# A graph-attention layer: the transposed input h made by ScalarE and VectorE and moved through HBM, instead of turned by TensorE

## The diff under test

ScalarE makes h with one activation (scale, bias and ReLU) at the start of its step; VectorE turns it in 32x32 squares ahead of the scores; four writes put it into HBM, and ScalarE issues the read that brings it back in the middle of its next step. ScalarE rounds what came back a step later, and GpSimd takes the rest. The first six graphs keep the transposes of TensorE. GpSimd makes the bias of that activation (`shift`) and no longer makes the rows of h after the sixth graph. The banks of PSUM that the transposes had are left out of the rotation, the statistics run one graph further ahead, and h_rows has 4 places.

```diff
-EVEN_USES = ["h_t", "qk0", "o", "qk1", "qk2", "v"]
-ODD_USES = ["av0", "av1", "h_t", "qk0", "o", "qk1", "qk2", "v"]
+EVEN_USES = ["qk0", "o", "qk1", "qk2", "v"]
+ODD_USES = ["av0", "av1", "qk0", "o", "qk1", "qk2", "v"]
...
+H_BY_PE = 6
...
@@ SyncE
             def step(s):
+                if there(s + 6):
+                    put_h_aside(s + 6)
                 if there(s + 3):
                     load_adj(s + 3)
+                if there(s - 1):
+                    put_aside(s - 1)
                 if there(s - 5):
                     store(s - 5)
                 if there(s + 10):
                     load_x(s + 10)
-                if there(s - 1):
-                    put_aside(s - 1)
+            def put_h_aside(graph):
+                n = h_place(graph, ASIDE_RING)
+                sp.wait_ge(s_h_turned, graph - H_BY_PE + 1)
+                if graph - ASIDE_RING >= H_BY_PE:
+                    sp.wait_ge(s_h_moved[h_place(graph - ASIDE_RING, 2)], h_landed(graph - ASIDE_RING, 2))
+                places = h_aside[n].rearrange("(j a) (i f) -> i a j f", j=squares, i=squares)
+                for i in range(squares):
+                    sp.dma_start(places[i], h_turned[i * SQUARE:(i + 1) * SQUARE, h_place(graph, 2), :, :, :
+                                                     ].rearrange("a j t n -> a j (t n)")).then_inc(s_h_aside[n], DMA)
@@ GpSimd
+            def rest_of_h(graph):
+                pool.wait_ge(s_h_hi, graph + 1)
+                nc.gpsimd.tensor_tensor(h_part_squares(h_lo, graph), moved_squares(graph),
+                                        h_part_squares(h_hi, graph).bitcast(F32), ALU.subtract).then_inc(s_h_rest, 1)
             def step(s):
                 if there(s - 1):
                     normalise(s - 1)
-                if there(s + 6):
-                    scale_of_h(s + 6)
-                if there(s + 5):
-                    make_h(s + 5)
-                if there(s + 6):
-                    root_of_h(s + 6)
+                if there(s + 7):
+                    scale_of_h(s + 7)
+                    root_of_h(s + 7)
+                if there(s + 4) and s + 4 >= H_BY_PE:
+                    rest_of_h(s + 4)
                 if there(s - 2):
                     add_bo(s - 2)
+                if there(s + 7):
+                    shift_of_h(s + 7)
@@ TensorE
-                if there(s + 4):
-                    transpose_h(s)
+                if s + 4 < H_BY_PE:
+                    transpose_h(s + 4)
@@ ScalarE
+            def make_h(graph):
+                place = graph % RING
+                act.wait_ge(s_small, 4 * graph + 4)
...
+                nc.scalar.activation(h_rows[:, graph % H_RING, :], x_in[:, graph % X_RING, :], ACT.Relu,
+                                     scale=rstd[:, place, :], bias=shift[:, place, :]).then_inc(s_h, 1)
+            def fetch_h(graph):
+                n = h_place(graph, ASIDE_RING)
+                act.wait_ge(s_h_aside[n], squares * h_landed(graph, ASIDE_RING))
+                if graph - 2 >= H_BY_PE:
+                    act.wait_ge(s_h_rest, graph - 2 - H_BY_PE + 1)
+                act.dma_start(h_moved[:, h_place(graph, 2), :, :, :].rearrange("p i t n -> p (i t n)"),
+                             h_aside[n]).then_inc(s_h_moved[h_place(graph, 2)], DMA)
...
                 if there(s - 1):
                     exponentials(s - 1, (11,))
+                if s >= 0 and there(s + 6):
+                    make_h(s + 6)
...
                 if there(s + 4):
-                    round_h(s)
+                    round_h(s + 4)
                 if there(s):
                     exponentials(s, (0,))
...
                 if pair_ahead:
                     copy_qk(s, 1)
+                if s >= 0 and H_BY_PE <= s + 5 < graphs:
+                    fetch_h(s + 5)
@@ VectorE
+            def turn_h(graph):
+                dve.wait_ge(s_h, graph + 1)
...
+                nc.vector.transpose(
+                    h_turned[:, h_place(graph, 2), :, :, :].rearrange("p j t n -> p t j n"),
+                    h_rows[:, graph % H_RING, :].rearrange("p (t j n) -> p t j n", t=tiles, j=squares)
+                    ).then_inc(s_h_turned, 1)
...
                 if there(s - 1):
                     factors(s - 1)
-                if there(s + 7):
-                    mean(s + 7)
+                if there(s + 8):
+                    mean(s + 8)
+                if there(s + 6) and s >= 0:
+                    turn_h(s + 6)
                 if s % 2 and there(s - 5):
                     rest_of_o(s - 5)
                     rest_of_o(s - 4)
                 if there(s):
                     for j in range(quads):
                         bias_scores(s, j)
-                if there(s + 4):
-                    rest_of_h(s)
+                if 0 <= s and s + 4 < H_BY_PE:
+                    rest_of_h(s + 4)
                 if there(s - 1):
                     turn_squares(s - 1)
```

More of the change, by code:

```diff
@@ L17 @@
 X_RING = 12
+H_RING = 4
 V_RING = 8
@@ L26 @@
 BANKS = 4
-EVEN_USES = ["h_t", "qk0", "o", "qk1", "qk2", "v"]
-ODD_USES = ["av0", "av1", "h_t", "qk0", "o", "qk1", "qk2", "v"]
+EVEN_USES = ["qk0", "o", "qk1", "qk2", "v"]
+ODD_USES = ["av0", "av1", "qk0", "o", "qk1", "qk2", "v"]
 USES = [(0, name) for name in EVEN_USES] + [(1, name) for name in ODD_USES]
-AHEAD = {"av0": -5, "av1": -4, "h_t": 4, "o": -5, "v": 2}
+AHEAD = {"av0": -5, "av1": -4, "o": -5, "v": 2}
+H_BY_PE = 6
 BY_PE = 3
@@ L42 @@
 TURN, SCORE = "turn", "score"
-TILE_BANKS = {3: ((TURN, 2), (TURN, 0), (TURN, 0)), 2: ((SCORE, 0), (SCORE, 1), (SCORE, 2)),
+TILE_BANKS = {3: ((TURN, 0), (TURN, 2), (TURN, 2)), 2: ((SCORE, 0), (SCORE, 1), (SCORE, 2)),
               1: ((SCORE, 0), (SCORE, 1), (SCORE, 2))}
-AV_BANKS = {6: (TURN, 3), 5: (TURN, 1), 4: (SCORE, 3), 3: (TURN, 3), 2: (TURN, 1)}
-LAST_AV_BANKS = ((TURN, 3), (TURN, 2), (SCORE, 0))
-O_BANKS = {7: (TURN, 0), 6: (TURN, 2), 5: (TURN, 1), 4: (TURN, 2), 3: (TURN, 0), 2: (SCORE, 3), 1: (TURN, 0)}
+AV_BANKS = {6: (TURN, 1), 5: (TURN, 3), 4: (SCORE, 3), 3: (TURN, 1), 2: (TURN, 3)}
+LAST_AV_BANKS = ((TURN, 1), (TURN, 0), (SCORE, 0))
+O_BANKS = {7: (TURN, 2), 6: (TURN, 0), 5: (TURN, 3), 4: (TURN, 0), 3: (TURN, 2), 2: (SCORE, 3), 1: (TURN, 2)}
 EXP_ORDER = [t * 4 + j for half in (0, 2) for t in range(3) for j in (half, half + 1)]
@@ L107, in attention_layer @@
         rstd = sb("rstd", [RING, 1])
-        h_rows = sb("h_rows", [2, width])
+        shift = sb("shift", [RING, 1])
+        h_rows = sb("h_rows", [H_RING, width])
+        h_turned = sb("h_turned", [2, squares, tiles, SQUARE])
+        h_moved = sb("h_moved", [2, squares, tiles, SQUARE])
         h_hi = sb("h_hi", [2, tiles, PAIR, nodes], F32R)
@@ L131, in attention_layer @@
                  for n in range(ASIDE_RING)]
+        h_aside = [nc.dram_tensor(f"h_aside{n}", [128, width], F32, kind="Internal").ap()
+                   for n in range(ASIDE_RING)]
         ps_scores = [ctx.enter_context(nc.psum_tensor(f"ps_scores{j}", [128, 512], F32))
@@ L144, in attention_layer @@
         s_moved = [sem(f"s_moved{s}") for s in range(2)]
+        s_h_aside = [sem(f"s_h_aside{s}") for s in range(ASIDE_RING)]
+        s_h_moved = [sem(f"s_h_moved{s}") for s in range(2)]
         s_fetched_last = sem("s_fetched_last")
@@ L154, in attention_layer @@
         s_h_t = sem("s_h_t")
+        s_h_turned = sem("s_h_turned")
+        s_h_rest = sem("s_h_rest")
         s_qk = sem("s_qk")
@@ L192, in in_bank @@
         def in_bank(step, name):
-            if step < 0 and name == "h_t":
-                return ps_scores[step % quads]
             return ps_turn[turn(step, name) % BANKS]
@@ L220, in channels, with h_bank, h_landed, h_place @@
             return slice(c * 128, (c + 1) * 128) if n in "qk" else slice(0, width)
+        def h_bank(graph):
+            return ps_scores[graph] if graph < 4 else in_bank(graph - 4, "o")
+        def h_landed(graph, ring):
+            return DMA * ((graph - H_BY_PE) // ring + 1)
+        def h_place(graph, ring):
+            return (graph - H_BY_PE) % ring
+        def wait_for_h_lo(eng, graph):
+            if graph < H_BY_PE:
+                eng.wait_ge(s_h_lo, graph + 1)
+            else:
+                eng.wait_ge(s_h_rest, graph - H_BY_PE + 1)
+        def h_part(part, graph):
+            return part[:, graph // PAIR % 2, :, graph % PAIR, :]
+        def h_part_squares(part, graph):
+            return h_part(part, graph).rearrange("p t (i n) -> p t i n", i=squares)
+        def moved_squares(graph):
+            return h_moved[:, h_place(graph, 2), :, :, :].rearrange("p i t n -> p t i n")
         def av_bank(graph):
@@ L320, in root_of_h, with shift_of_h, make_first_h @@
                 place = graph % RING
-                pool.wait_ge(s_small, 3 * graph + 2)
+                pool.wait_ge(s_small, 4 * graph + 2)
                 nc.gpsimd.tensor_tensor(rstd[:, place, :], var_eps[:, place, :], minus_half[:],
```

(118 more changed lines are left out.)

## The computation

```python
h = jnp.maximum(_layernorm(x, axis=-1), 0.0)
q = (h @ Wq.T).reshape(B, N, 12, 32)
k = (h @ Wk.T).reshape(B, N, 12, 32)
v = (h @ Wv.T + bv).reshape(B, N, 12, 32)
a = jnp.einsum('bnhd,bmhd->bhnm', q, k) * 384 ** -0.5 + adj[:, None, :, :]
a = softmax(a)                      # rows that are all zero give zero
o = jnp.einsum('bhnm,bmhd->bnhd', a, v).reshape(B, N, 384)
out = x + o @ Wo.T + bo
```

## Baseline

| measured | value |
|---|---|
| median of 3 runs | 1115.52 us (1113.96 to 1116.38) |
| profiled execution | 1114.65 us, span 1112.8 us |
| TensorE (PE) busy | 1089.6 us, 98% |
| VectorE (DVE) busy | 1055.8 us, 95% |
| ScalarE (ACT) busy | 886.4 us, 80% |
| GpSimd (POOL) busy | 826.5 us, 74% |
| DMA | 260.56 MB, 234 GB/s |
| chain that ended last | PE 93%, ACT 3%, DVE 2% |

### One profiled run, no edit

How to read it: one execution, slowest core, us unless ns; L and a number is a source line. 1 busy time by engine, 2 the same in 40 slices (tenths; PEclk the granted TensorE clock), 3 DMA queues, 4 the chain that set the end, 5 groups by cost and what they waited for, 6 DMA issues and landing times.

```text
span 1112.8 us, 37846 instructions
## 1 busy us (share of the span) xinstructions
PE 1089.6 (98%) x12324; PEld 1023.4 (92%) x12324; DVE 1055.8 (95%) x4235; ACT 886.4 (80%) x3858; POOL 826.5 (74%) x1159
## 2 busy tenths in 40 slices
PE   6799999999999999999999999999999999999997
PEld 5789999999999999999999999999999999999996
DVE  5899999999999999999999999999999999999986
ACT  4888888887887887888788788788888878878875
POOL 5677777877877877877877777777778778778753
DMA  6377787787787777777877877877877877877763
GB/s 189 108 233 236 231 266 233 233 269 224 242 263 221 253 252 228 257 248 226 261 240 231 264 230 234 264 232 232 269 226 237 264 228 244 261 229 241 238 200 132
DMA packets 147379, 260.56 MB, mean 234 GB/s; under 512 B 16240, under 2 KB 131184, under 8 KB 147184
## 3 DMA queue, kind: packets, MB, share of 16 engines
q1 hardware_dynamic: 129328, 160.62, 45.0%
q10 hardware_dynamic: 17856, 97.53, 28.5%
HBM read 134.61 MB, written 123.47 MB: 232 GB/s over the span
## 4 chain that ended last, share of the span: by engine, by line
PE 93%; ACT 3%; DVE 2%; issue 1%; POOL 1%; DMA 0%; ACTq 0%; POOLq 0%
PE ps_turn L440 70%; PE ps_scores L491 10%; PE ps_turn L501 8%; PE ps_turn L453 5%; ACT probs L703 2%; DVE scores L861 1%; ACT qk_t L676 0%; POOL h_rows L329 0%; PE ps_scores L532 0%; DMA x_in<-in_x 0%; PE ps_turn L609 0%; PE ps_scores L453 0%; PE ps_scores L440 0%; POOL rstd L322 0%; DVE probs L923 0%
## 5 line engine op out<-in xcount | busy, mean ns | idle before, releaser
L703 ACT ACTIVATE probs<-scores,minus_max 128x128 f32<-128x128 f32 x1536 | 597.8, 394 | 108.0 <-DVE minus_max L861 108.0
L345 POOL TENSOR_TENSOR probs<-probs,factor 128x512 f32<-128x512 f32 x381 | 385.9, 1041 | 263.0 <-DVE factor L894 263.0
L861 DVE CUSTOM_DVE_ANT_0 scores<-ps_scores,adj_in 128x128 f32<-128x128 f32 x1536 | 334.5, 286 | 3.5 <-PE ps_scores L491 2.9
L703 ACT ACTIVATION_READ_ACCUMULATOR probs<-scores,minus_max 128x1 f32 x1536 | 295.1, 192 | 0.0
L879 DVE STREAM_TRANSPOSE turned<-probs 128x1536 f32<-128x1536 f32 x125 | 221.8, 1774 | 0.4 <-POOL probs L345 0.4
L870 DVE TENSOR_REDUCE max_abs<-scores 128x12 f32<-128x1536 f32 x128 | 221.7, 1732 | 0.0
L440 PE MATMUL ps_turn<-h_hi,w_k_hi 128*128 128x256 f32 x576 | 167.5, 291 | 4.8 <-DVE h_lo L848 3.2
L440 PE MATMUL ps_turn<-h_hi,w_q_hi 128*128 128x256 f32 x576 | 167.2, 290 | 4.7 <-DVE h_lo L848 4.7
L440 PE MATMUL ps_turn<-h_hi,w_q_lo 128*128 128x256 f32 x576 | 162.5, 282 | 0.0
L440 PE MATMUL ps_turn<-h_lo,w_q_hi 128*128 128x256 f32 x576 | 162.3, 282 | 0.0
L440 PE MATMUL ps_turn<-h_lo,w_k_hi 128*128 128x256 f32 x576 | 161.8, 281 | 0.0
(11 more groups left out here) (84 smaller groups left out, 2370.0 us busy)
## 6 DMA issues: line engine op xcount, KB each, us to landing
aside<-turned SPq DMA_DIRECT2D x500, 192.0 KB, 4.9
attn_t<-aside ACTq DMA_DIRECT2D x124, 768.0 KB, 5.8
x_in<-in_x SPq DMA_DIRECT2D x128, 192.0 KB, 6.5
out_rows_dram<-out_rows SPq DMA_DIRECT2D x128, 192.0 KB, 4.3
adj_in<-in_adj SPq DMA_DIRECT2D x128, 64.0 KB, 5.2
attn_t<-aside SPq DMA_DIRECT2D x1, 768.0 KB, 5.4
w_q<-in_L_gnn_Wq SPq DMA_DIRECT2D x1, 576.0 KB, 5.3
w_k<-in_L_gnn_Wk SPq DMA_DIRECT2D x1, 576.0 KB, 6.5
```

The source lines that it names most:

```text
L345: nc.gpsimd.tensor_tensor(probs[:, b, of, :], probs[:, b, of, :], factor[:, b, of].unsqueeze(2).to_broadcast([128, quads, nodes]), ALU.mul ...
L703: last = nc.scalar.activation(probs[:, b, h, :], scores[:, b, h // quads, h % quads, :], ACT.Exp, scale=-1.0, bias=minus_max[:, b, h // qu ...
L861: last = nc.vector.tensor_tensor_reduce(out=scores[:, graph % 2, t, j, :], in0=ps_scores[j][:, t * nodes:(t + 1) * nodes], in1=adj_in[:, p ...
```

## Forecast, written ahead of the run

The prediction took the VectorE-ScalarE loop as the bound, beside TensorE at 98%. About 0.7 us a pair over sixty-one pairs gave 42 us, about 1158 us; with a few microseconds allowed for the fetch it predicted 1161 us, range 1125 to 1192 us.

## On the chip

New time over old: 1.0318, so slower.

The changed kernel takes 1151.16 us (median of 4 runs, 1150.0 to 1152.01) against 1115.95 us for the kernel before beside it: 1.0318 times as long, 95% interval 1.0306 to 1.0330, or 35 us slower. The profiled execution took 1151.22 us, its span is 1149.4 us, and the granted TensorE clock was 0.997 (1.000 before).

The account below looks back on a forecast made before the run.

Parts of the forecast that it names:

- TensorE at 98% was not the only limit: Where the change acts, the loop of VectorE and ScalarE is as long a limit, with 0.20 us of slack a pair.
- The size, forecast as 0.7 us a pair and 42 us: Square transpose between reciprocal and scores: 0.44 us a step, 0.88 us a pair less 0.20 us slack; sixty-one pairs.
- ScalarE's new activation fills idle time and costs nothing: ScalarE's activation making h fills idle time before the scores, so it is not in the sum.
- a late return of h from HBM might add a few microseconds: ScalarE rounds h 5 to 6 us after issuing the read; a same-size load takes 6.5 us; a few microseconds allowed.
- The strongest way to a faster kernel: Loop finds room, TensorE truly limits: half its 67.8 us returns, about 1082 us; chance of faster by over 0.2%: 0.17.

## Looking back

### Why the prediction was right, and where a step of it missed

**The main cause.** VectorE's new square transpose of h, put ahead of the scores, lengthens a loop of VectorE and ScalarE that sets the length of a step: the reciprocal waits for the last exponential, the next scores stand behind the reciprocal on VectorE, and the first exponential waits for the scores. With such a transpose alone put into the kernel before, ahead of the scores, with most of the rest of h behind the scores left out in exchange and nothing of h moved through HBM, the kernel took 1149.3 us. The change took 1151.2 us, the kernel before 1116.0 us. The change puts two pieces of work into that loop, the transpose (560 ns) and, on ScalarE, an activation that makes h (0.60 us), which in part hide each other. The pair of steps read grew from 16.83 to 17.46 us. With the transpose behind the scores, the activation behind ScalarE's two roundings of o, and x loaded earlier (which by itself changed nothing: 1151.6 us), all else of the change kept, the kernel took 1113.3 us.

**That TensorE at 98% was not the only limit: right.** The Trainium skill, "Perfetto Trace Analysis" (Identifying the Most-Contended Engine), says to optimize the engine of the highest occupancy first; it does not take matmul busy time as a good measure for TensorE, and names the busy share of the weight loads as one to use instead. In the profile before, the weight loads were busy 92% of the span and VectorE 95%, so by these two shares VectorE came first, although TensorE's matmuls showed 98%. TensorE's relief gave nothing back in the changed kernel: TensorE came to wait 58.3 us for ScalarE's copies of q and k. VectorE's share does not tell where in its list added work costs time, though: with the transpose alone in the kernel before, VectorE was busy for 1054.7 us instead of 1055.8 us, and the kernel was 33 to 34 us slower.

**The size, forecast as 0.7 us a pair and 42 us: nearly right.** It was 0.63 us a pair. The even step grew by 0.41 us where 0.44 us had been forecast, a quarter of the time of the square transpose of the probabilities (1774 ns). The odd step grew by 0.22 us where 0.24 us had been forecast, as 0.20 us in which VectorE had waited for a rounded o was filled. Sixty-one pairs make 38 us; 35 us were measured. The profiled spans differ by 36.6 us, and the profiled execution of the kernel before was 1.3 us under its median.

**That ScalarE's new activation fills idle time and costs nothing: wrong.** It was looked at as work between the last exponential and the next scores, where ScalarE does have idle time in an even step. In an odd step it stands ahead of two roundings of o, and VectorE needs those before the scores. The miss didn't show in the sum, and that is luck: either piece brings VectorE's second rest of o to about the same point, 1.73 us after the reciprocal (1.51 us before), and they don't add up. In odd steps of 8.99 us before, the transpose alone made 9.17 us, the activation alone (the transpose behind the scores, x loaded early) 9.21 us, and both together 9.21 us. With the activation left in its place the kernel took 1130.7 us; with the activation moved as well, the odd step fell to 8.69 us and the kernel to 1113.3 us.

**That a late return of h from HBM might add a few microseconds: it did not.** The allowance came from a load of the same size that landed in 6.5 us. The read of h landed in 3.6 us, and leaving out the whole way through HBM gave 1150.8 us, no change.

**The strongest way to a faster kernel, with room in the loop, TensorE as the true limit and 1082 us, did not come.** The loop found no room, as the work that left VectorE lay behind the scores. VectorE's busy time fell by 2.9 us over the span, but its reciprocal then waited 70.9 us for ScalarE instead of 3.5 us.

### What to carry to other kernels

When two engines wait for each other once in a step, time the loop from one wait to its next turn, and price a new piece of work by whether it stands inside that path, not by the engine's busy share: here the transpose ahead of the scores cost 33 to 34 us alone, and moving it behind them in the changed kernel gave 21 us back (with x loaded early in both kernels), as the activation still held the odd steps. Look at everything ahead of the waiting point on both engines' lists, since two additions can hide each other. When such a piece is moved, look also at what its later end delays in the lists of other engines, as here the loads of x on SyncE, which stood behind writes that waited for the moved transpose.

### What was not expected of the hardware

DMA was busy 0.76 of a pair's time before and 0.89 after the change, with 0.95 in the even step. Even so the small reads landed soon: h in 3.6 us and x in 5.8 us (6.5 us before); the large read of the probabilities landed later, in 6.7 us (5.8 us before). With the transpose moved behind the scores, what made x late was the order of issue: SyncE's writes of h waited 191.1 us for the transpose in the whole run (30.5 us in the changed kernel), and the load of x stands behind them in SyncE's list. VectorE waited 1.09 us for x in one odd step and 25.5 us in all. With the load of x issued first and two more places for it, that kernel went from 1142.5 to 1130.7 us.

The Trainium skill, "Perfetto Trace Analysis" (Tensor Engine Instruction (MATMUL, LD_WEIGHTS)), calls VectorE and ScalarE strict FIFO (first in, first out). The trace agrees: in those 1.09 us VectorE stood idle and started nothing that stands behind the instruction that waited for x. And the place of one VectorE instruction in its list, with the same early load of x in both kernels, changed the time from 1151.6 to 1130.7 us.
